# Graph attention with fp32 products replaced by three fp16 products of split numbers

**Profiler page.** One profiled execution on the slowest core, in us unless ns is written; L12 is line 12 of the kernel. 1 busy time (PEld: TensorE's weight loads), 2 busy tenths in 40 slices (PEclk: granted clock), 3 DMA queues, 4 the chain that ended last, 5 costly groups with the idle time before them and its releaser, 6 DMA issues. The chain is left out here.

```text
span 1770.8 us, 24953 instructions
## 1 busy us (share of the span) xinstructions
PE 1477.6 (83%) x8597; PEld 1006.8 (57%) x8597; DVE 746.4 (42%) x1615; ACT 638.7 (36%) x1029; POOL 151.2 (9%) x194
## 2 busy tenths in 40 slices
PE   2858887999997518898527599999999999986999
PEld 2548886888886505566326444454445454573445
DVE  8588863444444336776268321121112021232111
ACT  0449993434333217655237411221122001042222
POOL 1100000000001340000252400000000000020000
PEclk9958887999998559999858799999999999967999
DMA  7013448333310243440230466456545655110001
GB/s 186 12 36 125 132 130 174 78 77 76 76 20 1 67 142 130 141 141 21 65 77 1 106 142 126 87 101 130 128 86 99 132 107 105 18 33 3 20 15 38
DMA packets 131017, 149.80 MB, mean 85 GB/s; under 512 B 22968, under 2 KB 122376, under 8 KB 130182
## 3 DMA queue, kind: packets, MB, share of 16 engines
q1 hardware_dynamic: 122214, 138.15, 33.6%
q0 software_dynamic: 8736, 10.77, 2.2%
HBM read 114.96 MB, written 34.22 MB: 84 GB/s over the span
## 5 line engine op out<-in xcount | busy, mean ns | idle before, releaser
L1658 PE MATMUL pa<-a_chunk,parts 125*128 125x500 f16 (+1 forms) x2100 | 411.4, 356 | 11.6 <-issue 6.5
L1658 PEld LDWEIGHTS pa<-a_chunk,parts 125*128 125x128 f16 x2100 | 193.1, 98 | 223.2 <-issue 22.5
L912 PE MATMUL acc<-h,e 125*125 125x257 f32 x1250 | 276.0, 384 | 15.2 <-DVE e L890 15.2
L912 PEld LDWEIGHTS acc<-h,e 125*125 125x125 f32 x1250 | 237.2, 190 | 53.9 <-DVE e L890 15.9
L847 ACT ACTIVATE et<-s_part,t_bias 125x500 f32<-125x500 f32 (+1 forms) x175 | 113.2, 664 | 180.5 <-DVE e L890 166.8
L1790 DVE TENSOR_TENSOR rows_all<-pa,dinv_all 128x500 f32<-128x500 f32 (+1 forms) x42 | 26.2, 623 | 339.2 <-PE pa L1658 339.2
L890 DVE SCALAR_TENSOR_TENSOR e<-et,a_chunk 125x500 f32<-125x500 f32 (+1 forms) x175 | 106.6, 622 | 146.9 <-PE acc L912 131.0
L1725 ACT ACTIVATE rows_all<-rows_all 128x500 f16<-128x500 f32 (+1 forms) x42 | 24.2, 575 | 397.7 <-DVE rows_all L1790 397.7
L667 ACT ACTIVATE ai<-count 125x500 f16<-125x500 f32 (+1 forms) x175 | 107.1, 761 | 30.3 <-PE count L708 29.8
L1245 PE MATMUL pye<-w2p,hmp 128*128 128x256 f16 (+1 forms) x768 | 92.2, 284 | 22.9 <-DVE hmp L1336 14.8
L1245 PEld LDWEIGHTS pye<-w2p,hmp 128*128 128x128 f16 (+1 forms) x768 | 79.7, 110 | 35.3 <-issue 22.3
(11 more groups left out here) (373 smaller groups left out, 1939.8 us busy)
## 6 DMA issues: line engine op xcount, KB each, us to landing
a_chunk<-AT_dram SPq DMA_DIRECT2D x23, 2734.4 KB
AT_dram<-at SPq DMA_DIRECT2D x25, 683.6 KB
w<-in_L_ffn_w SPq DMA_DIRECT2D x16, 1024.0 KB, 8.4
a_chunk<-AT_dram SPq DMA_DIRECT2D x23, 317.4 KB
buf_dram<-zeros SPq DMA_DIRECT2D x4, 1024.0 KB, 15.2
xe<-buf_dram SPq DMA_DIRECT2D x8, 512.0 KB, 8.9
ybuf_dram<-yo POOLq DMA_DIRECT2D x24, 128.0 KB, 5.3
X<-in_x SPq DMA_DIRECT2D x1, 2800.0 KB
```

The lines of the kernel that those rows point to most:

```text
L912: mm = nc.tensor.matmul(acc[k][b][:], e[:, j % UN, b * B:(b + 1) * B], h1[:, j, :], start=(j == 0), stop=(j == NB - 1))
L1658: mm = t_.matmul(pa[ch.k][m][:, 0:ch.nb * B], parts[l % 2][:, q, j, m * P:(m + 1) * P], a_chunk[:, ch.k, j, 0:ch.nb * B], start=(q == 0 an ...
```

**Old kernel.**

| What | Value |
|---|---|
| Median of 3 runs | 1766.88 us (1764.49 to 1772.28) |
| Span of the profiled execution | 1770.8 us |
| TensorE busy, whole span | 1477.6 us (83%) |
| VectorE busy, whole span | 746.4 us (42%) |
| ScalarE busy, whole span | 638.7 us (36%) |
| Attention products (L912), first to last start | 282.8 to 561.7 us |
| Feature loop: first transpose of a normalised block | 47.96 us |
| One normalised block of 125 x 256 on ScalarE (L200) | 0.58 us |
| One table load on ScalarE | 1.28 us |

**Computes.**

```python
x_n = _layernorm(x)                     # 3125 x 256
h = x_n @ W                             # 256 x 256
s = h @ a[:256]; t = h @ a[256:]
logit = s[src] + t[dst]                 # 53125 edges
e = exp(-leaky_relu(logit, 0.2))
rowsum = segment_sum(e, src)
h_prime = segment_sum(e[:, None] * h[dst], src) / rowsum[:, None]
x = x + relu(h_prime)
```

**Patch.**

`h1` becomes two fp16 tiles, high and low part. When a block is made, ScalarE copies the weighted row to fp16, and VectorE subtracts that from the fp32 value to give the low part. The weights get a common scale, whose logarithm is worked out from the squares of W ahead of the loop and is added inside the exponential. In the attention stage the neighbour blocks are taken in groups of five. For a group ScalarE makes five exponentials (`et`, now two buffers of a group); VectorE multiplies with A in one instruction of 125 x 2500, in place; ScalarE copies it to fp16 (`e_hi`); VectorE subtracts (`e_lo`). TensorE does high x high, high x low and low x high.

```diff
+        self.w_all = s.sb("w_all", [B, NB])
...
         def weighted(t, u, first):
-            dve.wait_ge(self.s_w, t + 1)
-            v.tensor_scalar(h1[:, t, 0:D], ph[u % 3][:, 0:D], h1[:, t, D:D + 1], None, ALU.mult).then_inc(self.s_h1, 1)
+            dve.wait_ge(self.s_hhi, t + 1)
+            v.scalar_tensor_tensor(h1[:, 1, t, 0:D], ph[u % 3][:, 0:D], w_all[:, bass.ds(t, 1)], h1[:, 0, t, 0:D],
+                                   ALU.mult, ALU.subtract).then_inc(self.s_h1, 1)
...
     def scalar(self, act):
         norm.std(nc, act)
+        act.wait_ge(self.s_wcat, 1)
+        nc.scalar.activation(self.w_sq[:], self.w_cat[:], ACT.Square).then_inc(self.s_sq, 1)
+        act.wait_ge(self.s_mx, 1)
+        nc.scalar.activation(self.logs[:, 1:2], self.col[:, 1:2], ACT.Sqrt, scale=float(D)).then_inc(self.s_log, 1)
+        nc.scalar.activation(self.logs[:, 0:1], self.col[:, 0:1], ACT.Ln, scale=float(D)).then_inc(self.s_log, 1)
...
         def weight(t, u, first):
             act.wait_ge(self.s_st, t + 1)
-            nc.scalar.activation(h1[:, t, D:D + 1], st_cols[:, t, 1:2], ACT.Exp, scale=-0.2).then_inc(self.s_w, 1)
+            nc.scalar.activation(w_all[:, bass.ds(t, 1)], st_cols[:, t, 1:2], ACT.Exp, scale=-0.2, bias=self.ln_s[0:B, 0:1]).then_inc(self.s_w, 1)
+            act.wait_ge(self.s_w, t + 1)
+            nc.scalar.activation(h1[:, 0, t, 0:D], ph[u % 3][:, 0:D], ACT.Copy, scale=w_all[:, bass.ds(t, 1)]).then_inc(self.s_hhi, 1)
...
+        pe.wait_ge(self.s_sq, 1)
+        for k in range(KD):
+            mm = t_.matmul(pw[:, 0:D + 2], c["ones"][:], self.w_sq[:, k, :], start=(k == 0), stop=(k == KD - 1))
+        mm.then_inc(self.s_psq, 1)
...
                 @block.scalar
+                    def exponentials(c_, k, g, q, nb, loop):
+                        n = c_ * GC + g
+                        if g == 0:
+                            act.wait_ge(s_sl[k], 16 * landed(c_, k, loop))
+                        if not (isinstance(n, int) and n < 2):
+                            act.wait_ge(s_lo, n - 1)
+                        for j in range(UN):
+                            at = UN * g + j
+                            ins = a_.activation(et[:, q, j, 0:nb * B], s_part[:, k, 0:nb * B], ACT.Exp,
+                                                bias=t_bias[:, at:at + 1], scale=-0.8)
+                        ins.then_inc(s_exp, 1)
+
+                    def high(n, q, nb):
+                        act.wait_ge(s_e, n + 1)
+                        if not (isinstance(n, int) and n < 2):
+                            act.wait_ge(s_mm, 2 * n - 3)
+                        a_.activation(e_hi[:, q, :, 0:nb * B], et[:, q, :, 0:nb * B], ACT.Copy).then_inc(s_hi, 1)
+
+                    def step(c_, k, g, q, nb, loop):
+                        exponentials(c_, k, g, q, nb, loop)
+                        n = c_ * GC + g
+                        if not (isinstance(n, int) and n == 0):
+                            high(n - 1, 1 - q, CB if g == 0 else nb)
...
                 @block.vector
+                    def low(n, q, nb):
+                        dve.wait_ge(s_hi, n + 1)
+                        if not (isinstance(n, int) and n < 2):
+                            dve.wait_ge(s_mm, 2 * n - 2)
+                        v.tensor_tensor(e_lo[:, q, :, 0:nb * B], et[:, q, :, 0:nb * B], e_hi[:, q, :, 0:nb * B],
+                                        ALU.subtract).then_inc(s_lo, 1)
+
+                    def step(c_, k, g, q, nb, loop):
...
+                        dve.wait_ge(s_exp, n + 1)
+                        es = et[:, q, :, 0:nb * B]
+                        v.scalar_tensor_tensor(es, es, 1.0, a_chunk[:, k, UN * g:UN * (g + 1), 0:nb * B],
+                                               ALU.min, ALU.mult).then_inc(s_e, 1)
+                        if not (isinstance(n, int) and n == 0):
+                            low(n - 1, 1 - q, CB if g == 0 else nb)
+                        if g == 2 and not (isinstance(c_, int) and c_ == 0):
+                            finish(c_ - 1, 1 - k, CB)
...
                 @block.tensor
+                        pe.wait_ge(s_hi, n + 1)
+                        for j in range(UN):
+                            at = UN * g + j
                             for b in range(nb):
+                                for part in range(2):
+                                    mm = t_.matmul(acc[k][b][:], e_hi[:, q, j, b * B:(b + 1) * B], h1[:, part, at, :],
+                                                   start=(at == 0 and part == 0), stop=False)
+                        mm.then_inc(s_mm, 1)
+                        pe.wait_ge(s_lo, n + 1)
+                        for j in range(UN):
+                            at = UN * g + j
+                            for b in range(nb):
+                                mm = t_.matmul(acc[k][b][:], e_lo[:, q, j, b * B:(b + 1) * B], h1[:, 0, at, :],
+                                               start=False, stop=(at == NB - 1))
+                        mm.then_inc(s_mm, 1)
```

More of the change, by code:

```diff
@@ L9 @@
 from contextlib import ExitStack
+import numpy as np
 import concourse.bass as bass
@@ L230, in __init__ @@
         self.a_cols = s.sb("a_cols", [P, 2 * KD])
+        self.w_sq = s.sb("w_sq_h", [P, KD, D + 2])
+        self.col = s.sb("h_col", [P, 2])
+        self.logs = s.sb("h_logs", [P, 2])
+        self.ln_s = s.sb("ln_s", [P, 1])
+        self.w_all = s.sb("w_all", [B, NB])
         (self.s_st, self.s_w, self.s_h1, self.s_fin, self.s_srow, self.s_wt, self.s_acol, self.s_wa, self.s_wcat, self.s_x,
-         self.s_m, self.s_wl, self.s_al, self.s_so) = (
-            s.sem("C_" + n) for n in ("st", "w", "h1", "fin", "srow", "wt", "acol", "wa", "wcat", "x", "m", "wl", "al", "so"))
+         self.s_m, self.s_wl, self.s_al, self.s_so, self.s_sq, self.s_psq, self.s_mx, self.s_log, self.s_lns, self.s_hhi, self.s_whi) = (
+            s.sem("C_" + n) for n in ("st", "w", "h1", "fin", "srow", "wt", "acol", "wa", "wcat", "x", "m", "wl", "al", "so",
+                                      "sq", "psq", "mx", "log", "lns", "hhi", "whi"))
     def load(self, sp):
@@ L247, in vector @@
         v, w_cat, st_cols, h1 = nc.vector, self.w_cat, self.st_cols, io["h1"]
+        ln_s, logs, w_all = self.ln_s, self.logs, self.w_all
         dve.wait_ge(self.s_x, 32)
@@ L261, in vector, with log_scale @@
         v.tensor_copy(w_cat[:, :, D:D + 2], pw[:, 0:2 * KD].rearrange("p (k a) -> p k a", a=2)).then_inc(self.s_wcat, 1)
+        dve.wait_ge(self.s_psq, 1)
+        v.tensor_reduce(self.col[:, 0:1], pw[:, 0:D], AX.X, ALU.max)
+        v.tensor_copy(self.col[:, 1:2], pw[:, D + 1:D + 2]).then_inc(self.s_mx, 1)
+        def log_scale():
+            dve.wait_ge(self.s_log, 2)
+            v.tensor_scalar(ln_s[:], logs[:, 0:1], 0.0, -0.5, ALU.max, ALU.mult).then_inc(self.s_lns, 1)
+            dve.wait_ge(self.s_lns, 1)
+            v.scalar_tensor_tensor(ln_s[:], logs[:, 1:2], -0.2, ln_s[:], ALU.mult, ALU.add).then_inc(self.s_lns, 1)
+            dve.wait_ge(self.s_lns, 2)
+            v.tensor_scalar(ln_s[:], ln_s[:], float(14 * np.log(2.0)), None, ALU.add).then_inc(self.s_lns, 1)
         def out(t, u, first):
@@ L266, in columns @@
         def columns(t, u, first):
+            if isinstance(t, int) and t == 0:
+                log_scale()
             dve.wait_ge(norm.s_used, t + 1)
@@ L275, in vector @@
         v.tensor_scalar(io["t_bias"][:], st_cols[:, :, 1], -0.8, None, ALU.mult)
+        dve.wait_ge(self.s_whi, 1)
+        v.tensor_tensor(h1[:, 1, :, D], w_all[:], h1[:, 0, :, D], ALU.subtract)
         dve.wait_ge(self.s_fin, 2)
@@ L280, in scalar @@
         nc, io, norm, X = self.nc, self.io, self.norm, self.X
-        st_cols, h1 = self.st_cols, io["h1"]
+        st_cols, h1, w_all, ph = self.st_cols, io["h1"], self.w_all, self.ph
         norm.std(nc, act)
+        act.wait_ge(self.s_wcat, 1)
[3 more added lines that the diff above has]
+        nc.scalar.activation(self.logs[:, 0:1], self.col[:, 0:1], ACT.Ln, scale=float(D)).then_inc(self.s_log, 1)
         act.wait_ge(norm.s_rstd, 1)
@@ L288, in weight @@
         def weight(t, u, first):
+            if isinstance(t, int) and t == 0:
+                act.wait_ge(self.s_lns, 3)
             act.wait_ge(self.s_st, t + 1)
-            nc.scalar.activation(h1[:, t, D:D + 1], st_cols[:, t, 1:2], ACT.Exp, scale=-0.2).then_inc(self.s_w, 1)
+            nc.scalar.activation(w_all[:, bass.ds(t, 1)], st_cols[:, t, 1:2], ACT.Exp, scale=-0.2, bias=self.ln_s[0:B, 0:1]).then_inc(self.s_w, 1)
+            act.wait_ge(self.s_w, t + 1)
+            nc.scalar.activation(h1[:, 0, t, 0:D], ph[u % 3][:, 0:D], ACT.Copy, scale=w_all[:, bass.ds(t, 1)]).then_inc(self.s_hhi, 1)
         staggered(act, body, skip, weight)
+        nc.scalar.activation(h1[:, 0, :, D], w_all[:], ACT.Copy).then_inc(self.s_whi, 1)
     def tensor(self, pe):
@@ L324, in tensor @@
         pe.wait_ge(self.s_fin, 1)
+        pe.wait_ge(self.s_mx, 1)
```

(54 more changed lines are left out.)

**Effect.** Run time went up by 0.93%.

The changed kernel took 1783.17 us (median of 4, 1780.27 to 1786.16) against 1767.16 us before (median of 4): 16.0 us longer, ratio 1.0093 with a 95% interval from 1.0073 to 1.0113. The whole interval lies above 1.005, so the change made the kernel slower, by a third of what was forecast.

A forecast was written before the change was run, and what follows sets the result against it. The prediction took TensorE to bound the attention stage before and a ring over ScalarE and VectorE after. Attention +22 us, features +11 us and clock +15 us gave 1815 us, range 1782 to 1850.

The forecast's parts named there:

- the ring: Attention stage: exponentials wait for an earlier group's low part, that for VectorE's product, that for exponentials; about 8.8 us a group.
- the clock's 15 us: Attention stage: TensorE rests 2 us in each 8.8, so spells at half clock add an estimated 15 us.
- the attention stage's 22 us: Attention stage: +13 us in six chunks at 45.5 against 43.3 us, one-block chunk 11 to 17 us, drain 3 us.
- The finish of a chunk: Attention stage: 4.4 us on VectorE at each chunk's finish, of which 1.5 us is not covered by exponentials.
- VectorE takes 2.7 us for 2500 elements: Attention stage: each of two VectorE instructions a group takes 2.7 us, by the slope from 125 to 500 elements.
- Making the features: Feature stage: a chain ahead of the loop, about 5 us, and a ScalarE copy for each block, +6 us; sum +11 us.
- The strongest way to a faster kernel: Attention stage: ring closes faster, TensorE sets the pace, -64 + 11, about 1714 us; chance of any faster outcome 0.12.

**Why the prediction was partly right and how its size failed.**

The main cause of the outcome. The change makes TensorE's work in the attention stage shorter by 49.3 us (276.0 to 226.7 us busy), and a ring over two engines keeps all of it. Exponentials of a group (ScalarE), the product with A written back into the same tile and the low part of the group before (both VectorE) run strictly one behind the other, 8.63 us a group, where TensorE needs 6.63. With the product written to a tile of its own, and only the waits that go with it changed, the kernel took 1720.95 instead of 1783.17 us. So with the ring the stage took 296.8 us against 292.0 before, +4.8 us, and the rest of the +16.0 us is the feature stage, +10.6 us in the traces.

The forecast was slower, by 48 us to 1815 us, with a range from 1782; measured were 1783.17 us, slower by 16.0. The direction and the ring came out as forecast. Two terms were far too large, the clock's 15 us and the attention stage's 22 us. Step by step:

- The order of the other engines makes a ring of about 8.8 us a group: right as a mechanism, 2% too long. The trace has 8.63 us. Putting the low part ahead of the product turned it into exponentials, copy and low part, 8.23 us, and the kernel to 1775.09 us.
- The finish of a chunk adds 1.5 us: right; its step took 10.25 instead of 8.63 us, 1.6 more. The first chunk has no finish, which the sum overlooked.
- VectorE takes 2.7 us for 2500 elements: right, 2.76 and 2.755 us, though worked out from 500. The Trainium skill, "VectorE: DVE Perf Modes", section on the TRN2 errata, has (N+151)/0.96 ns for the sum of two fp32 tensors; an estimate by it for 2500 elements is 2.76 us. The trace agrees for an fp32 tensor minus an fp16 one (2.755 us). The same table of the Trainium skill has 224 cycles and one for each element at 1.2 GHz for ScalarE from SBUF to SBUF. An estimate by it is 2.27 us for the copy, and the trace has 2.27; for 500 elements it is 0.60 us, which is the spacing of the five exponentials ((3.12 - 0.70)/4 = 0.605 us) and not the 0.70 us of one.
- Making the features gains 5 us ahead of the loop and 6 us in it: right in size, 5.6 and 5.0 us. With the feature stage put back, the time from the copy ahead of the loop to its end went from 52.3 to 40.6 us. The way to the 6 us was looser: the loop's pace was 1.58 us a block before and 1.75 after, but ScalarE was busy for 8.4 and 12.0 of 17 us (63 to 80 us), so it does not fill the loop. A second table load, 1.28 us in the first block, was not in the sum.
- TensorE's rests lower its clock, +15 us: this failed. The forecast carried the granted clock of another stage (0.77 at 84 of 100 us busy) over to this one and added its price to the path. In the full chunks TensorE was busy 34 to 35 of 43 us at a granted clock of 0.92 to 1.00, and the dips cost nothing, as another chain sets the pace there. With a third of the products left out the clock fell to 0.84, and the stage took 295.9 us, no more than the changed kernel's 296.8. In the last, one-block chunk TensorE does come last (VectorE waited 4.13 us for its last product), and there the clock costs something. Ten products took 1.27 us, and after rests of 2.57 and 1.05 us they took 2.42 us:

```profile
558.19 1.27 PE L985 MATMUL acc<-h,e_hi 125*125 125x257 f16 x10
...
568.92 2.42 PE L985 MATMUL acc<-h,e_hi 125*125 125x257 f16 x10 [1.05 <-ACT e_hi L916]
```

The granted clock was 1.00 from 558 to 562 us and 0.50 from 569 to 573 us, the two levels 2.4 and 1.2 GHz. An estimate from these rows is 2.4 us for the last 30 products (5.9 us instead of 3.5), less than the 5.0 us that the kernel before lost at its two ends (next point). The Trainium skill, "TensorE: Matmul & The Clock Gate", Part 1, says that idle time returns the engine from 2.4 to 1.2 GHz and activity releases it; the trace agrees.
- The attention stage is 22 us longer: this failed too, by 17 us. The sum set the new stage against an ideal old one, 6 x 43.3 + 11 = 270.8 us of products. The old stage's products really ran from 282.76 to 562.1 us, 279.3 us: 3.3 us of waiting for the finish of the sixth chunk and 5.0 us more for the same products at a reduced clock at both ends (276.0 busy - 6 x 43.36 - 25 x 0.434, with 43.36 us from the finish at 458.11 to the next at 501.47; the granted clock was 0.89 from 283 to 296 and 0.53 from 549 to 556 us). So 8.5 of the 17 us were in the kernel before already. The new stage was some 9 us shorter than forecast: its six large chunks took 263.5 us (first products at 294.70 and 558.19 us) instead of 6 x 45.5 = 273.0. A chunk with a finish took 44.75 us, the first, without one, 43.3, and the sixth 41.0, since its last groups already follow short instructions of the one-block chunk.
- The strongest way to a faster kernel, TensorE sets the pace, 1714 us: this did not happen, but it is what taking the ring away gave, 1720.95 us.

What stays open: the two unchanged parts were 2.6 and 4.9 us shorter in the changed kernel's profile. The four variants of the changed kernel show 1383 to 1386 us for the two together, the changed kernel 1382 and the one profile of before 1389. That profile is of the slowest of the first four executions. With a single profile of before, the spread of these stages can't be told from an effect of the later start.

**What to carry to other kernels.**

Before an expensive engine is relieved, write down for each buffer who fills it, who frees it and in which order each engine's program takes them, and add up the longest closed chain for one turn: here exponentials of 3.1 us, the product with A of 2.76 and the low part of 2.76, against 6.63 us of products on TensorE. Writing in place saves a buffer and ties the buffer's return to the last reader of the result; one more tile of 20 KB a partition was worth 62 us. A cost on an engine belongs into the sum only if that engine is on the chain, and the baseline of a stage is its measured length (279.3 us here), not its count of instructions times their steady spacing (270.8).

A helper value that is needed late shouldn't stand ahead of independent work in an engine's order. Here squares, column sums, root and logarithm of the scale stood ahead of the first normalised blocks, and the loop began 5.6 us later. What another order would give back was not measured.

**What the runs showed of the hardware.**

With the feature stage put back, GpSimd filled the unused low part with zeros (125 x 6425 fp16, 4.48 to 9.93 us). Three small VectorE casts between SBUF tiles, which started at 2.83 to 3.04 us, lasted until 10.0 to 10.1 us. In the changed kernel and in the one before, without that fill, the same casts ended at 4.6 to 4.7 us, just behind an earlier fill (128 x 2048 fp32, 2.73 to 4.53 us in all three). The profile shows them as long casts and not as a wait; the first line is of the kernel before, the others are of the kernel with the second fill:

```profile
2.83 1.79 DVE L428 CAST ident_h<-ident 128x128 f16<-128x128 f32 x1 [1.61 <-POOL blk L397]
...
2.83 7.18 DVE L440 CAST ident_h<-ident 128x128 f16<-128x128 f32 x1 [1.61 <-POOL blk L408]
2.97 7.05 DVE L441 CAST wbase<-wbase_i 125x5 f32<-125x5 int32 x1
3.04 7.04 DVE L442 CAST iota<-iota_i 128x128 bf16<-128x128 int32 x1
```

The Trainium skill, "SBUF — State Buffer", section "SBUF: two separate sides", describes a port pair that a GpSimd instruction and a VectorE one in a two-port mode lock against each other for a whole instruction, the other blocked until its end. The trace agrees as far as the ends go: the casts ended 0.1 to 0.2 us behind a fill in all three kernels, 5.4 us later with the second fill, and had nothing to do with the filled tile. That the casts ran in such a mode is not shown here.
